# The end of the group norm and of the late rotations, shared out anew between VectorE and GpSimd

### What does this kernel compute?

```python
def _apply_rope(t, offset=0):
    ...
    rot = jnp.concatenate([-t2, t1], axis=-1)
    return t * cos + rot * sin
...
    y = _wkv6(r, k, v, wdec, u)
    yh = y.reshape(B, T, H, N)
    mu = yh.mean(-1, keepdims=True)
    var = yh.var(-1, keepdims=True)
    yn = ((yh - mu) / jnp.sqrt(var + 0.00064)).reshape(B, T, C) * ln_g + ln_b
    return yn * g @ Wo
...
    x = L0_attn_a_x
    x = x + _L0_attn_a_ref(_layernorm(x, axis=-1), ...)
    x = x + _L0_ffn_ref(_layernorm(x, axis=-1), ...)
    x = x + _L0_attn_b_ref(_layernorm(x, axis=-1), ...)
    x = x + _L0_ffn_ref(_layernorm(x, axis=-1), ...)
```

### What was edited?

The group norm's scaling by the inverse deviation moves from GpSimd to VectorE, one tile behind the centring; GpSimd keeps the shift and the gate, and computes the factor of tile n before it ends tile n - 1. Of the late units' rotation, VectorE keeps the shuffle and the multiply by cosine; the multiply by sine and the add go to GpSimd, placed around the factors of the last layer norm, and each late unit has a `turned` tile of its own. Their split moves from ahead of the last FFN into its gate steps 0 to 6.

```diff
@@ -552,8 +556,19 @@
                     pool.wait_ge(ln_eps[k], 2 * b + f + 1)
                     pool.tensor_tensor(r_[:, 4 * f:4 * f + 4], v, half_neg[:, 0:4], ALU.pow).then_inc(ln_rstd[k], 1)
 
+                def turn_in(p, e):
+                    main, turned = ta[e % 4], turned_late[e - 4]
+                    sin = halves(rope[:, 1, HALF * (e // 2 % 2):HALF * (e // 2 % 2) + HALF])
+                    pool.wait_ge(rot_chain, 12 * p + e + 5)
+                    pool.tensor_tensor(turned, turned, sin, ALU.mult).then_inc(rot_sin, 1)
+                    pool.wait_ge(rot_sin, 4 * p + e - 3)
+                    wait_emptied(pool, p, "qk", e)
+                    pool.tensor_tensor(main, main, turned, ALU.add).then_inc(roped, 1)
+
                 ln_scale(0, 0, 0)
                 ln_scale(0, 0, 1)
+                for e in range(4, 8):
+                    turn_in(0, e)
 
                 for b in range(NB):
                     ahead = b + 1 < NB
@@ -641,24 +656,31 @@
                             pool.wait_ge(q3_updated, LEVELS * b + l)
                         pool.tensor_tensor(qv, qv, w, ALU.mult).then_inc(q3_updated, 1)
 
+                    def norm_end(n):
+                        z = xn[:, 2 * n:2 * n + 2, :]
+                        pool.wait_ge(gn_scaled, 4 * b + n + 1)
+                        pool.tensor_tensor(z, z, lng[:, 1:2, :].broadcast_to([128, 2, D]), ALU.add).then_inc(gn_shifted, 1)
+                        pool.wait_ge(gn_shifted, 4 * b + n + 1)
+                        pool.tensor_tensor(z, z, gt[:, 2 * n:2 * n + 2, :], ALU.mult).then_inc(gn_gated, 1)
+
                     for n in range(4):
                         pool.wait_ge(gn_aggr, 32 * b + 8 * n + 8)
                         v = gmv[:, n % 2, :, 1:2].rearrange("p i a -> p (i a)")
                         pool.tensor_scalar(v, v, 0.00064, 1.0, ALU.add, ALU.mult).then_inc(gn_eps, 1)
                         pool.wait_ge(gn_eps, 4 * b + n + 1)
                         pool.tensor_tensor(grs[:, n % 2, :], v, half_neg[:, :], ALU.pow).then_inc(gn_rstd, 1)
-                        pool.wait_ge(gn_rstd, 4 * b + n + 1)
-                        pool.wait_ge(gn_lng, 4 * b + n + 1)
-                        z = xn[:, 2 * n:2 * n + 2, :]
-                        zh = z.rearrange("p i (h j) -> p i h j", j=WH)
-                        r = grs[:, n % 2, :].rearrange("p (i h a) -> p i h a", i=2, a=1).broadcast_to([128, 2, 4, WH])
-                        pool.tensor_tensor(zh, zh, r, ALU.mult).then_inc(gn_chain, 1)
-                        pool.wait_ge(gn_chain, 12 * b + 3 * n + 1)
-                        pool.tensor_tensor(z, z, lng[:, 1:2, :].broadcast_to([128, 2, D]), ALU.add).then_inc(gn_chain, 1)
-                        pool.wait_ge(gn_chain, 12 * b + 3 * n + 2)
-                        pool.tensor_tensor(z, z, gt[:, 2 * n:2 * n + 2, :], ALU.mult).then_inc(gn_chain, 1)
+                        if n:
+                            norm_end(n - 1)
+                    norm_end(3)
+                    if ahead:
+                        turn_in(b + 1, 4)
                     ln_scale(3, b, 0)
+                    if ahead:
+                        turn_in(b + 1, 5)
+                        turn_in(b + 1, 6)
                     ln_scale(3, b, 1)
+                    if ahead:
+                        turn_in(b + 1, 7)
                     for e in range(2 * NM):
                         h_low_part(3, 1, e)
 
@@ -757,6 +779,10 @@
                                            scale=0.5 * S8).then_inc(tanh_done[s], 1)
                             if e:
                                 h_part(e - 1)
+                            if k == 3 and ahead and e < 4:
+                                high(b + 1, 4 + e)
+                            if k == 3 and ahead and 2 <= e < 6:
+                                mid(b + 1, 2 + e)
                         h_part(2 * NM - 1)
 
                     ffn(1, 0)
@@ -866,11 +892,6 @@
                         wait_filled(act, b, "zt", n)
                         act.activation(zT[:, c, HALF * f:HALF * f + HALF], bank(b, "zt", n)[:, :],
                                        ACT.Copy).then_inc(act_emptied, 1)
-                        if ahead and n % 2:
-                            high(b + 1, 4 + 2 * f)
-                            high(b + 1, 5 + 2 * f)
-                            mid(b + 1, 4 + 2 * f)
-                            mid(b + 1, 5 + 2 * f)
                     ffn(3, 1)
 
             @block.vector
@@ -903,19 +924,20 @@
                     f = e // 2 % 2
                     ps = halves(bank(p, "qk", e)[:, :])
                     cos, sin = (halves(rope[:, r, HALF * f:HALF * f + HALF]) for r in (0, 1))
-                    main, turned = ta[e % 4], turned_half[e % 2]
+                    main, turned = ta[e % 4], turned_half[e % 2] if e < 4 else turned_late[e - 4]
                     if e >= 4:
                         dve.wait_ge(lo_done, 8 * p + e - 3)
-                    if e >= 2:
+                    if e in (2, 3):
                         dve.wait_ge(roped, 8 * p + e - 1)
                     wait_filled(dve, p, "qk", e)
                     dve.stream_shuffle(turned, ps, ROTATE).then_inc(rot_chain, 1)
                     dve.tensor_tensor(main, ps, cos, ALU.mult).then_inc(dve_emptied, 1)
-                    dve.wait_ge(rot_chain, 16 * p + 2 * e + 1)
-                    dve.tensor_tensor(turned, turned, sin, ALU.mult).then_inc(rot_chain, 1)
-                    wait_emptied(dve, p, "qk", e)
-                    dve.wait_ge(rot_chain, 16 * p + 2 * e + 2)
-                    dve.tensor_tensor(main, main, turned, ALU.add).then_inc(roped, 1)
+                    if e < 4:
+                        dve.wait_ge(rot_chain, 12 * p + 2 * e + 1)
+                        dve.tensor_tensor(turned, turned, sin, ALU.mult).then_inc(rot_chain, 1)
+                        wait_emptied(dve, p, "qk", e)
+                        dve.wait_ge(rot_chain, 12 * p + 2 * e + 2)
+                        dve.tensor_tensor(main, main, turned, ALU.add).then_inc(roped, 1)
 
                 def remainder(p, e):
                     dve.wait_ge(hi_done, 8 * p + e + 1)
@@ -1068,6 +1090,10 @@
                                 if k == 1:
                                     ln_means(2, b, 0, stats, mv)
                             gate(k, s, e)
+                            if k == 3 and ahead and 1 <= e < 5:
+                                remainder(b + 1, 3 + e)
+                            if k == 3 and ahead and 3 <= e < 7:
+                                low(b + 1, 1 + e)
                             if e == 4 and k == 1 and ahead:
                                 x0_norm(b + 1, 0)
                             if e == 9 and k == 1:
@@ -1178,42 +1204,47 @@
                             if ch in (3, NT - 2):
                                 dve.wait_ge(s_chain, 14 * b + 2 * ch + c + 1)
                                 dve.engine_nop().then_inc(dve_emptied, 1)
-                    for n in range(4):
+                    def norm_sums(n):
                         wait_filled(dve, b, "y", n)
-                        if n >= 2:
-                            dve.wait_ge(gn_chain, 12 * b + 3 * (n - 2) + 1)
-                        ps = bank(b, "y", n)[:, :].rearrange("p (a j) -> p a j", j=WH)
-                        for a in range(8):
-                            dve.bn_stats(gst[:, a, :], ps[:, a, :]).then_inc(gn_stat, 1)
+                        for k in range(8):
+                            dve.bn_stats(gst[:, k, :], bank(b, "y", n)[:, WH * k:WH * k + WH]).then_inc(gn_stat, 1)
                         dve.wait_ge(gn_stat, 32 * b + 8 * n + 8)
-                        for a in range(8):
-                            dve.bn_aggr(gmv[:, n % 2, a, :], gst[:, a, :]).then_inc(gn_aggr, 1)
+                        for k in range(8):
+                            dve.bn_aggr(gmv[:, n % 2, k, :], gst[:, k, :]).then_inc(gn_aggr, 1)
+
+                    def norm_centre(n):
+                        z = xn[:, 2 * n:2 * n + 2, :]
                         dve.wait_ge(gn_aggr, 32 * b + 8 * n + 8)
-                        z = xn[:, 2 * n:2 * n + 2, :]
                         dve.tensor_tensor(z.rearrange("p i (h j) -> p i h j", j=WH),
                                           bank(b, "y", n)[:, :].rearrange("p (i h j) -> p i h j", i=2, j=WH),
                                           gmv[:, n % 2, :, 0:1].rearrange("p (i h) a -> p i h a", i=2).broadcast_to([128, 2, 4, WH]),
                                           ALU.subtract).then_inc(dve_emptied, 1)
                         wait_emptied(dve, b, "y", n)
-                        dve.tensor_tensor(z, z, lng[:, 0:1, :].broadcast_to([128, 2, D]), ALU.mult).then_inc(gn_lng, 1)
+                        dve.tensor_tensor(z, z, lng[:, 0:1, :].broadcast_to([128, 2, D]), ALU.mult).then_inc(gn_gained, 1)
+
+                    def norm_scale(n):
```

(34 more changed lines are left out.)

### Where does the old version spend its time?

How to read it: one execution, slowest core, us unless ns; L and a number is a source line. 1 busy time by engine, 2 the same in 40 slices (tenths; PEclk the granted TensorE clock), 3 DMA queues, 4 the chain that set the end, 5 groups by cost and what they waited for, 6 DMA issues and landing times.

```text
span 3501.6 us, 47094 instructions
## 1 busy us (share of the span) xinstructions
PE 3000.5 (86%) x17056; PEld 1850.4 (53%) x17056; DVE 2487.5 (71%) x5137; ACT 1311.2 (37%) x2721; POOL 1307.0 (37%) x1244
## 2 busy tenths in 40 slices
PE   2488989889889888889888898898988889898898
PEld 1236565365743567345763457635565355653667
DVE  4675787667775677856878568775687757876565
ACT  0264223622336322453225531265313643236322
POOL 0023551235512454124631347213462235522455
PEclk9699999999999999899998999899998999999999
DMA  3600032000510006000150002400023000330000
GB/s 130 110 2 13 19 64 54 2 13 19 79 39 13 2 19 98 20 14 10 29 97 2 14 10 46 80 2 13 19 46 71 2 13 19 52 66 2 1 1 13
DMA packets 68885, 115.01 MB, mean 33 GB/s; under 512 B 10795, under 2 KB 64075, under 8 KB 65531
## 3 DMA queue, kind: packets, MB, share of 16 engines
q1 hardware_dynamic: 68627, 111.51, 16.2%
HBM read 74.69 MB, written 33.65 MB: 31 GB/s over the span
## 4 chain that ended last, share of the span: by engine, by line
PE 46%; DVE 32%; POOL 9%; issue 5%; ACT 4%; DMA 2%; SPq 0%; DVEq 0%; ACTq 0%; POOLq 0%
DVE mxp L967 9%; PE PB L1311 7%; PE PB L1296 5%; PE PB L1386 5%; PE PB L1371 5%; PE PB L1282 4%; DVE arena L1156 4%; PE PB L1425 3%; PE PB L1344 3%; DVE arena L1165 2%; PE PB L1460 2%; DVE attn L890 2%; ACT arena L722 2%; PE PB L1450 2%; DVE stats L879 1%
## 5 line engine op out<-in xcount | busy, mean ns | idle before, releaser
L967 DVE TENSOR_REDUCE mxp<-PB 128x1 f32<-128x512 f32 (+3 forms) x1536 | 752.9, 549 | 160.8 <-PE PB L1282 87.1
L722 ACT ACTIVATE arena<-PB 128x512 f32<-128x512 f32 (+3 forms) x1536 | 650.5, 508 | 455.5 <-PE PB L1296 450.6
L1282 PE MATMUL PB<-arena 96*128 96x512 bf16 (+3 forms) x1536 | 513.0, 362 | 106.7 <-DVE mxp L967 64.3
L582 POOL TENSOR_SCALAR_AFFINE_SELECT arena<-arena 128x512 f32<-128x512 f32 x256 | 163.5, 639 | 1003.7 <-ACT arena L722 1003.3
L1296 PE MATMUL PB<-arena 99*128 99x512 bf16 (+3 forms) x1536 | 467.7, 344 | 26.5 <-DMA arena<-augT 19.3
L1282 PEld LDWEIGHTS PB<-arena 96*128 96x128 bf16 x1536 | 154.8, 102 | 428.0 <-DVE mxp L967 326.1
L1311 PE MATMUL PB<-arena 128*32 128x512 f32 (+3 forms) x3072 | 339.9, 515 | 15.5 <-ACT attn L711 13.7
L1371 PE MATMUL PB<-xh,wgu 128*128 128x512 f32 x768 | 313.7, 408 | 42.3 <-DVE xl L1034 29.0
L592 POOL TENSOR_TENSOR hl<-arena,hh 128x512 fp32r<-128x512 f32 x192 | 248.3, 1293 | 262.3 <-ACT hh L747 256.9
L1371 PE MATMUL PB<-xl,wgu 128*128 128x512 f32 x768 | 309.6, 403 | 2.8 <-issue 2.8
L1555 PE MATMUL PB<-arena 128*128 128x128 f32 x1792 | 235.4, 283 | 56.1 <-DVE arena L1156 46.7
(11 more groups left out here) (139 smaller groups left out, 5372.6 us busy)
## 6 DMA issues: line engine op xcount, KB each, us to landing
arena<-parts SPq DMA_DIRECT2D x112, 256.0 KB, 9.7
parts<-arena SPq DMA_DIRECT2D x192, 128.0 KB
arena<-parts SPq DMA_DIRECT2D x16, 768.0 KB, 18.4
arena<-in_x SPq DMA_DIRECT2D x16, 512.0 KB, 4.5
arena<-parts SPq DMA_DIRECT2D x16, 512.0 KB, 21.0
xres<-in_x SPq DMA_DIRECT2D x16, 512.0 KB, 4.8
out<-xres SPq DMA_DIRECT2D x16, 512.0 KB, 3.4
wgu<-arena SPq DMA_DIRECT2D x2, 768.0 KB, 4.5
```

What stands on the lines that cost most here:

```text
L582: pool.affine_select(out=a, in_=a, compare_op=ALU.is_ge, fill=0.0, base=0, pattern=[[0, HG], [1, 128]], channel_multiplier=-1).then_inc(ma ...
L722: act.activation(pt[:, U % 3, h, 0:n], bank(b, "score", t)[:, 0:n], ACT.Exp, scale=DH ** -0.5).then_inc(act_emptied, 1)
L967: dve.reduce_max(mxp[:, g % 2, h, col:col + 1], bank(b, "max", g * NPC + k)[:, 0:n], axis=AX.X).then_inc(dve_emptied, 1)
L1282: last = mm(ps[:, 0:n], qst[0:AUG, h, 128 * i:128 * i + 128], kst[0:AUG, h, s0:s0 + n], start=True, stop=not diag)
```

### How fast was the old version?

| | us |
|---|---|
| time, median of 3 runs (lowest, highest) | 3501.13 (3500.01, 3502.6) |
| the profiled execution: its time, its span | 3503.35, 3501.6 |
| TensorE busy | 3000.5 (86%) |
| VectorE busy | 2487.5 (71%) |
| ScalarE busy | 1311.2 (37%) |
| GpSimd busy | 1307.0 (37%) |
| chain that ended last: TensorE, VectorE, GpSimd | 46%, 32%, 9% |

### What happened to the run time?

Change in run time: -0.19%.

The changed kernel takes 3494.73 us (median of 20 runs, 3489.38 to 3500.89) against 3501.86 us before (20 runs, 3492.44 to 3506.26). The ratio is 0.9981, 95% interval 0.9974 to 0.9988: 7 us less, a saving of 0.12 to 0.26% by the interval. The profiled execution has a span of 3492.6 us, 9.0 less than before.

A forecast was written before the change was run, and what follows sets the result against it. It took GpSimd, then VectorE, to bound each batch between group norm and the last FFN's first gate step. Seven batches gave 28 us, the last 5, the prologue minus 2: 31 us faster, 3470 us, range 3446 to 3491.

The forecast's parts named there:

- seven batches with a next one: Each batch followed by another: earlier first gate step, partly given back in the last FFN, net gain 4 us each.
- the last batch: The batch with no late units of a next batch ahead of it: claimed to gain 5 us.
- the prologue: Before the batches: its late units now pass through GpSimd, claimed to lose 1 to 2 us.
- the stretch: Group norm to first gate step of the last FFN: the gate step should start 8 to 9 us earlier.
- VectorE's work: Before the first gate step: about 13.5 us leaves VectorE, four scales of 2.8 us come, net some 10 us.
- The scale: Group norm scaling moved to VectorE: four operations at 0.69 us, 2.8 us per batch.
- the layer norm's factors: On GpSimd before the last FFN: about 3 us earlier, even with the 3 us turn of unit 4 ahead.
- the wait of the last scale for GpSimd's power: In the group norm: VectorE's last scale waits for the fourth tile's power, 1.5 us given back.
- remainders, lows and copies: Between the last FFN's first seven gate steps: VectorE lags TensorE, charged 4.5 us; ScalarE's eight copies about level with VectorE.

### Why was the prediction wrong?

The forecast was 3470 us, 31 us faster, with 3446 to 3491 as the range; the kernel went from 3501.86 to 3494.73 us, 7 us faster. The direction was right, the size four times too large.

The forecast was a sum: seven batches with a next one at 4 us each, 5 us in the last batch, less 2 us in the prologue. The traces, one execution each, show 2.0 us in each of the seven (14 us), 3.3 in the last and nothing in the prologue; the attention stages, which had no term, took back 9.4 us, and the stages between them and the group norm gave 1.6. Together that is about the 9.0 us by which the two profiled spans differ.

**The main cause: VectorE's operations that take their inputs from SBUF wait for GpSimd's, so that work moved to GpSimd was in part still paid on VectorE.** In the stretch from the first group norm statistics to the first gate step of the last FFN, the forecast let VectorE's work fall by about 10.7 us and the stretch by 8 to 9. Measured, its busy time fell from 41.2 to 36.4 us and the stretch from 48.0 to 43.8 us on average. The step that failed is the price of what stayed on VectorE or came to it. The scale was put at 0.69 us and took 1.75 in two of four tiles, where it began just behind a GpSimd operation, 2 us a batch more than forecast. The layer norm operations were not in the sum at all, since the change doesn't touch them, and two sets of four went from 1.38 to 3.27 and 3.29 us, 3.8 us a batch, because a turn (GpSimd's multiply by sine and add for one late unit) now runs beside each. The untouched multiply by `ln_g` went from 0.69 to 1.04 us in two of four tiles, 0.7 us more. With the turns cut to one column (which leaves out nearly all of the late rotation) both layer norm sets were back at 1.38 us and the stretch took 38.2 us. That kernel took 3438.6 us, 1.6% less than before; by the traces 39 of its 56 us against the changed kernel came from the stretch and 20 from shorter attention stages, of which more below. With all turns moved behind the factors of the last layer norm the first set was back at 1.38 us and the second took 5.26. For the scale no run took GpSimd's operation away from beside it; there the two durations, 0.66 us without and 1.75 us with one running, are the evidence. The trace of the kernel before had shown the effect (an add on VectorE of 1.54 us against 0.69 elsewhere); the forecast used it to price what leaves VectorE, and not what stays.

The Trainium skill, page "SBUF — State Buffer", section "Who interferes with whom", says that VectorE and GpSimd share a pair of ports as an exclusive lock held for a whole instruction, that `tensor_scalar` can be among the operations that contend and a `tensor_tensor` with both inputs in SBUF contends with GpSimd's reads, while one with at most one SBUF input outside the two-port modes doesn't. This case's traces agree: the scale of 0.66 us takes 1.75 beside a GpSimd operation of 1.26, four `tensor_scalar` of the layer norm take 3.27 us beside a turn and 1.38 without, while the subtraction of the mean, which reads PSUM, takes 0.68 us with GpSimd busy beside it.

**The order on GpSimd** cost little. The forecast had the layer norm's factors about 3 us sooner in spite of the turn ahead of them, and the first layer norm operation began 2.6 us sooner behind the first statistics (27.9 us against 30.5). VectorE's wait for the first factors rose from 1.50 to 2.14 us; the wait of the last scale for GpSimd's power (charged at 1.5 us) measured 1.82.

**The gate steps and behind.** 4.5 us were charged for remainders, lows and copies that now stand between the first gate steps. From the first to the ninth they took about 4 us more (13.8 to 17.7), but the rest of the FFN 1.8 us less (23.4 to 21.6), 2.2 us net. This term was too dear by half, which by luck hid part of the first error: the stretch gained 4.2 us in place of 8 to 9. With the turns cut to one column these gate steps still took 17.7 to 18.1 us, so the turns where they stand don't lengthen them. With all turns behind both sets of factors they took 19.1.

**The attention stage** was held at its length, and got 9.4 us longer over the eight batches (979.5 to 988.9 us). In the second to eighth batch it took 119.7 to 119.9 us or 122.7 to 122.8 before, and 122.0 to 122.3 after. In the third batch the same 715 matmuls took 109.3 us of TensorE in place of 106.8, at a mean granted clock of 0.89 against 0.91. That the late stores beside the stage are not the cause was shown by adding two useless VectorE multiplies ahead of the last FFN's gate steps to each batch but the last of the changed kernel: attention went to 120.2 us, with the stores as they were, and the kernel to 0.9963 of before. With four of them attention stayed at 122.3 us and the kernel took 1.0040 of before. So the length of this stage changes with what runs ahead of it, by the moment at which it begins or by what the engines did until then; which of the two is open. Without these 9.4 us the time would have been some 3485 us, an estimate by that difference alone, inside the range of the forecast, with the stretch priced just as wrongly.

**The two ends.** The last batch was to gain 5 us and gained 3.8 us in the stretch and lost 0.5 behind it; the prologue was to lose 1 to 2 us and lost none, the attention beginning at 117.5 us in both.

**Was either half enough?** No. The group norm's half alone (the scale on VectorE, the late units as before) took 1.0074 of the time before, the stretch 51.7 us with VectorE busy 44.4. The rotation's half alone (the late units' change, the group norm as before) took 1.0032: its stretch was 2.1 us shorter, with VectorE idle 10.1 us in one for GpSimd's factors, and the gate steps took that back. Only both together shorten the kernel.

### What carries over to other kernels?

When work moves from VectorE to GpSimd, price also the VectorE operations that stay and will now run beside it: here each one that took its inputs from SBUF could be held for the rest of a GpSimd operation, and in a run of short ones it was held again at each. The subtraction that read PSUM was not held (0.68 us with GpSimd busy beside it), so such operations are the better neighbours for GpSimd's long ones; no run here tried a program placed that way throughout. And a local gain of a few microseconds per pass must be read over the whole pass: here a stage that nobody touched took back 9.4 of 17 us, at a lower granted clock of TensorE.

### What did the runs show of the hardware that was not expected?

- Where both engines had several operations on SBUF in line they alternated: four VectorE operations of about 0.35 us took 5.26 us beside four GpSimd operations of 1.26 to 1.31, 3.27 beside two.
- Two multiplies that nobody needs, 1.4 us in each of seven batches, came out with the lower time (3486.64 us, 0.9963 of before; 3494.73 without, 0.9981; the intervals touch at 0.9974), and four with a higher one (3515.26, 1.0040 of before). TensorE's time at 1.2 GHz in the attention stage was 20.5 us in each later batch with two, and 27.3 us with none and with four. What makes it so is open.
